# A transformer block in fp32 on one core: one bank of score maxima goes through ScalarE, the row's turn stands between the products, VectorE evicts the outputs

## The edit

The first bank of a step's first half batch is copied by ScalarE from PSUM to a new SBUF tile `early`, ahead of the step's exponentials. VectorE reduces the second bank first and then `early`. The matmul that reuses the first bank waits for the copy, no longer for the reduction. The row's turn moves from ahead of the products to between the two products of a step. VectorE, at the head of a step and ahead of its reductions, makes the two evictions of a finished block.

```diff
+    early = A.sb("early", [128, 512])
...
+    s_cp = A.sem("cp")
...
             if kind == "st":
                 e.wait_ge(s_p, n + 1)
+            elif kind == "mx" and n % 4 == 0:
+                e.wait_ge(s_cp, n // 4 + 1)
             elif kind == "mx":
-                e.wait_ge(s_mx, n + 1)
+                e.wait_ge(s_mx, n if n % 4 == 1 else n + 1)
...
             for u in s.units[1:2]:
                 score_max(*u)
+            if s.now is not None:
+                products(2 * s.now)
             if s.late is not None:
                 max_rows(s.late, s.slot)
+            if s.now is not None:
+                products(2 * s.now + 1)
             if s.turn is not None:
                 turn(s.turn, s.turned)
-            if s.now is not None:
-                for q in range(2):
-                    products(2 * s.now + q)
...
-            for a in range(2):
-                col = k % 2 * 2 + a
-                e.wait_ge(s_s, 2 * (n - THERE) + a + 1)
-                e.tensor_reduce(mx[:, k // 2, col:col + 1], bank(slots[a])[:, :], AX.X, ALU.max).then_inc(s_mx, 1)
+            m, c = 2 * (n - THERE), k % 2
+            for a in (0, 1) if c else (1, 0):
+                src = bank(slots[a])[:, :]
+                if c or a:
+                    e.wait_ge(s_s, m + a + 1)
+                else:
+                    e.wait_ge(s_cp, m // 4 + 1)
+                    src = early[:, :]
+                col = 2 * c + a
+                e.tensor_reduce(mx[:, k // 2, col:col + 1], src, AX.X, ALU.max).then_inc(s_mx, 1)
...
         for s in plan:
+            if s.block is not None:
+                i = s.block % 2
+                e.wait_ge(s_pv, 8 * (s.block + 1))
+                if s.block > 1:
+                    e.wait_ge(s_oc, s.block - 1)
+                e.tensor_copy(oa[i][:, :], op[64:64 + VW, :]).then_inc(s_oa, 1)
+                e.tensor_copy(ob[i][:, :], op[0:VW, :]).then_inc(s_oa, 1)
             if s.hb == 0:
                 tile.low(e)
...
     def scalar(e):
+        def first_out(n, slot, _):
+
+            m = 2 * (n - THERE)
+            e.wait_ge(s_s, m + 1)
+            if m:
+                e.wait_ge(s_mx, m - 2)
+            e.activation(early[:, :], bank(slot)[:, :], ACT.Copy).then_inc(s_cp, 1)
+
...
         for s in plan:
-            if s.block is not None:
-                i = s.block % 2
-                e.wait_ge(s_pv, 8 * (s.block + 1))
-                if s.block > 1:
-                    e.wait_ge(s_oc, s.block - 1)
-                e.activation(oa[i][:, :], op[64:64 + VW, :], ACT.Copy).then_inc(s_oa, 1)
-                e.activation(ob[i][:, :], op[0:VW, :], ACT.Copy).then_inc(s_oa, 1)
             if s.hb == 0:
                 tile.evict(e)
+            for u in s.units[0:1]:
+                first_out(*u)
             for x, *slots in s.scores:
                 for a in range(2):
                     exps(x + a, slots[a])
```

## What the kernel has to compute

```python
ada = silu(c) @ W_ada + b_ada          # shift, scale, gate for both halves
h = modulate(layernorm(x), shift_msa, scale_msa)
q, k, v = split(h @ W_qkv + b_qkv)     # 16 heads, D = 36
scores = einsum('blhd,bmhd->bhlm', q * D ** -0.5, k)
o = einsum('bhlm,bmhd->blhd', softmax(scores), v)
x = x + gate_msa * (o @ W_proj + b_proj)
h = modulate(layernorm(x), shift_mlp, scale_mlp)
x = x + gate_mlp * (gelu(h @ W_fc1 + b_fc1) @ W_fc2 + b_fc2)
```

## Baseline

| | before |
|---|---|
| median of 3 runs | 3410.93 us (3408.7 to 3413.32) |
| profiled execution, its time | 3409.07 us |
| its span in the profile | 3407.3 us |
| granted TensorE clock, mean | 0.998 |
| TensorE matmul busy | 3364.8 us (99%) |
| VectorE busy | 1985.1 us (58%) |
| ScalarE busy | 1581.9 us (46%) |
| GpSimd busy | 358.7 us (11%) |

### One profiled run, no edit

The page is one execution under the profiler, slowest core; times in us unless marked ns, Lnnn a source line. Parts: engine busy times, 40 slices in busy tenths (PEclk is TensorE's granted clock), DMA queues, the critical chain, the costliest instruction groups (busy, mean ns, idle before and its releaser), DMA issues. The chain is left out here.

```text
span 3407.3 us, 51541 instructions
## 1 busy us (share of the span) xinstructions
PE 3364.8 (99%) x19303; PEld 2198.4 (65%) x19303; DVE 1985.1 (58%) x3754; ACT 1581.9 (46%) x2933; POOL 358.7 (11%) x284
## 2 busy tenths in 40 slices
PE   9999999999999999999999999999999999999999
PEld 7888744444444444444444444447988889898988
DVE  6445477777777777777777777775643333423332
ACT  3322366666666666666666666665531111212120
POOL 0000000111100000010000000014610101000000
PEclk9999999999999999999999999999999999999999
DMA  7553432423223232222313223225751213321211
GB/s 230 177 181 134 153 70 45 82 53 71 61 44 73 42 74 43 59 60 44 76 42 65 52 49 68 42 71 161 265 166 51 80 51 98 121 83 45 79 52 53
DMA packets 145159, 295.28 MB, mean 87 GB/s; under 512 B 22079, under 2 KB 45119, under 8 KB 137998
## 3 DMA queue, kind: packets, MB, share of 16 engines
q1 hardware_dynamic: 144910, 291.99, 32.0%
HBM read 192.95 MB, written 97.26 MB: 85 GB/s over the span
## 5 line engine op out<-in xcount | busy, mean ns | idle before, releaser
L1295 DVE TENSOR_REDUCE q_mx<-b_st 128x1 f32<-128x512 f32 x2016 | 1251.5, 682 | 532.0 <-PE b_st L1230 532.0
L1351 ACT ACTIVATE b_pt<-b_st 128x512 f32<-128x512 f32 x2048 | 1051.6, 597 | 573.7 <-PE b_st L1250 573.7
L1262 PE MATMUL b_op<-b_pt,b_vs 128*37 128x512 f32 x4096 | 1003.1, 600 | 0.4 <-ACT b_ob L1360 0.4
L1262 PEld LDWEIGHTS b_op<-b_pt,b_vs 128*37 128x37 f32 x4096 | 249.5, 113 | 386.2 <-issue 191.1
L2100 PE MATMUL d_pm<-d_vh,d_ah 128*128 128x288 f32 x1152 | 339.4, 295 | 0.4 <-DVE d_al L2138 0.4
L2101 PE MATMUL d_pm<-d_vl,d_ah 128*128 128x288 f32 x1152 | 339.5, 295 | 0.0
L2102 PE MATMUL d_pm<-d_vh,d_al 128*128 128x288 f32 x1152 | 339.3, 295 | 0.0
L1419 POOL TENSOR_TENSOR w_oc<-b_oa,b_ob 37x512 f32<-37x512 f32 x127 | 160.8, 1266 | 1580.6 <-ACT b_ob L1360 1574.5
L1230 PEld LDWEIGHTS b_st<-q_hh,b_qa 36*128 36x128 f32 x1024 | 142.4, 184 | 255.2 <-DVE q_mx L1295 147.1
L1230 PEld LDWEIGHTS b_st<-q_ks,q_qs 36*128 36x128 f32 x992 | 138.1, 185 | 250.8 <-DVE q_mx L1295 144.7
L1230 PE MATMUL b_st<-q_hh,b_qa 36*128 36x512 f32 x1024 | 273.6, 470 | 0.6 <-DVE q_mx L1295 0.5
(11 more groups left out here) (410 smaller groups left out, 4629.7 us busy)
## 6 DMA issues: line engine op xcount, KB each, us to landing
qkh<-a_th SPq DMA_DIRECT2D x72, 256.0 KB, 2.0
qkl<-a_tl SPq DMA_DIRECT2D x72, 256.0 KB, 2.3
d_yi<-y SPq DMA_DIRECT2D x64, 288.0 KB, 3.0
n_oi<-hw SPq DMA_DIRECT2D x12, 1024.0 KB, 5.8
vd<-a_vx SPq DMA_DIRECT2D x8, 1184.0 KB, 6.6
b_vs<-vd SPq DMA_DIRECT2D x32, 296.0 KB, 6.8
a_x<-in_x SPq DMA_DIRECT2D x8, 1152.0 KB, 6.8
q_qs<-qkh SPq DMA_DIRECT2D x32, 288.0 KB
```

The lines of the kernel that those rows point to most:

```text
L1262: ins = e.matmul(op[64 * a:64 * a + VW, :], vs[h % 2][:, j + 8 * a, :], pt[g % NP][:, a * 512:a * 512 + 512], start=j == 0, stop=j == 7)
L1295: e.tensor_reduce(mx[:, k // 2, col:col + 1], bank(slots[a])[:, :], AX.X, ALU.max).then_inc(s_mx, 1)
L1351: e.activation(pt[g % NP][:, a * 512:a * 512 + 512], bank(k)[:, :], ACT.Exp, scale=SCALE).then_inc(s_p, 1)
```

## A guess before measuring

TensorE's chain in attention, with one wait for the first bank's release, was taken as the bound. About 58 us from the copy and 30 from the row's turn, evictions uncharged, made minus 88 us: 3323 us, range 3285 to 3370.

## Timing with the edit

The edit saved 3.1% of the run time.

| | before | after |
|---|---|---|
| median | 3410.15 us (3408.7 to 3413.32) | 3303.53 us (3299.94 to 3306.24) |
| ratio to before, 95% interval | | 0.9685 (0.9669 to 0.9702) |
| span of the profiled execution | 3407.3 us | 3298.2 us |
| granted TensorE clock, mean | 0.998 | 0.999 |
| TensorE matmul busy | 3364.8 us | 3279.3 us |

The kernel became 106.6 us faster, at the same clock, although both VectorE and ScalarE work longer. The timeline of the kernel after shows four steps of attention; in it L1234 is the matmul for maxima, L1239 the row's turn, L1266 the products. The columns are start and length in us, engine, line, and in brackets the idle time before with what ended it.

The account below looks back on a forecast made before the run.

Parts of the forecast that it names:

- What bounds the kernel: Attention steps: TensorE never rests long, but one weight load waits for VectorE's first reduction; all products queue behind it.
- The copy's worth in each step: First bank's release by ScalarE instead of VectorE: 0.09 to 0.14 us in each of 504 steps, about 58 us.
- The 0.09: First bank's release: ScalarE takes 595 ns for 512 columns against VectorE's 682, so it comes 0.09 us sooner.
- The part for ScalarE starting sooner behind TensorE: First bank's release: a few hundredths of a us more if ScalarE starts sooner behind TensorE than VectorE does.
- The row's turn: Every fourth attention step: its wait for VectorE's second reduction should go, 0.24 us x 127, about 30 us.
- The evictions at no charge: One step in four: evictions add about 1.3 us to VectorE but should end before the products start; nothing charged.
- the path to slower: 128 blocks: evictions delay products some 0.5 us each, late exponentials hold the copy; near 3440 us, chance of slower 0.09.

## Review

### Why the prediction was right, and which term was too small

**The main cause of the gain.** The forecast was 3323 us, 88 below the kernel before; 3303.5 was measured, 107 below. Attention's step was held up by one wait: the matmul into the last bank for maxima reuses the bank that the same step's first matmul filled, and could not load its weights before that bank had been read. ScalarE's copy lets go of it 0.15 us sooner in the step (load at 1.19 instead of 1.34 us), and an ordinary step falls from 3.62 to 3.46 us. That is 0.16 us in each of the 504 steps that have such a copy, 81 us; another 28 us come from the row's turn, which no longer waits for VectorE. That it is this release, and not ScalarE's part or the new places, was shown by shortening VectorE's first reduction to 128 columns in the kernel before (384 columns left out), with nothing copied or moved: 3297.7 us, against 3303.5 with the change and 3410 before. The opposite also held: with the evictions put ahead of that reduction on VectorE and no copy, the release came later, one step in four grew from 3.62 to 4.45 us, and the kernel took 3517.2 us.

**What bounds the kernel: right.** The prediction named that bank's release as the one wait in a step that TensorE otherwise fills. The run with the shorter reduction confirms it: with the evictions and the turn in their old places an ordinary step takes 3.47 us there, as it does with the whole change (3.46).

**The copy's worth in each step: right in kind, too small.** The forecast put the earlier release by ScalarE's copy at 0.09 to 0.14 us a step, about 58 us in all; the trace shows 0.16 us (3.62 to 3.46), 0.16 x 504 = 81 us. This term is what the forecast's sum lacked. The 0.09 was the difference of durations alone, and it stood: 597 ns against 682. The part for ScalarE starting sooner behind TensorE, put at a few hundredths, was undersized: ScalarE's copy starts 0.54 us after the step's first weight load, VectorE's reduction started 0.60 after it, so that 0.06 us comes on top. The two make the 0.15 us by which the load moved. The Trainium skill, page "Perfetto Trace Analysis", section "Optimizing Scalar/DVE Operations", puts the overhead of access to PSUM at about 125 ns for VectorE and about 51 ns for ScalarE. The traces agree with its direction in the start alone, where ScalarE is 0.06 us ahead; in the durations no such overhead shows.

The durations differ for another reason, by an estimate from two sizes of each. ScalarE's copy took 597 ns for 512 columns and 277 for 128, VectorE's reduction 682 and 291. A column then costs ScalarE 0.83 ns and VectorE 1.02, which makes the whole 0.085 us and a little more, and what does not grow with the columns is about 170 ns for ScalarE and 161 for VectorE.

**How much was there to take: not asked, and worth asking.** With ScalarE copying only 128 of the 512 columns (the rest left over from the first half batch), the two weight loads of the last pair for maxima go together and the step is still 3.45 us (3299.5 us in all). The forecast counted what the copy saves and not what the wait held. The 0.14 us that still stood between those loads after the change looked like 71 us more, and was nearly all slack. The wait held some 0.17 us, and the copy took about 0.16 of it.

**The row's turn: right in size, and one cause served twice.** The row's turn is the matmul with the identity in every fourth step. The prediction said 0.24 us in each of 127 steps, 30 us, from the place between the products and from the bank being reduced first. The row's surcharge over an ordinary step fell from 0.44 to 0.22 us (4.06 - 3.62, 3.68 - 3.46), 28 us. Either part alone removes the wait: with only the turn moved, the row's step fell from 4.06 to 3.83 us, and with the turn put back ahead of the products in the changed kernel, it stayed at 3.67 and the kernel at 3299.2 us. Within the change, the place of the turn adds nothing that was measured. With only the turn moved the whole kernel gained 21 us where its steps give 29: its profiled execution was 28.8 us ahead until close to the end of attention, and lost part of it in a wait of 1.87 us for VectorE there and in two stretches at the lower of TensorE's two clock levels (1.2 GHz), some 6 us right behind that wait and 3.4 us after attention. Why that wait grew is open.

**The evictions at no charge: right, but only together with the copy.** The prediction charged nothing for moving the two evictions of a finished block to VectorE, as they should end before the products start. VectorE ends its second eviction 0.08 us before the products load, and with a handover of 0.05 us that was close. That step takes 3.45 us like the others, so the path to slower that was named (products behind the evictions, a copy held by late exponentials, 3440 us) did not open; the copy found ScalarE idle for 0.9 us and more. The move has a reason of its own: with the evictions left on ScalarE, the copy waits behind them, that step takes 4.14 us, and the kernel 3385.7 us, so 82 of the 107 us are lost. Without the copy the move costs 107 us. The copy and the move of the evictions are one change; neither is to be judged alone.

### What to carry to other kernels

Where banks go round in a ring, look for the load that reuses a bank filled in the same step, and ask which single read lets go of it: its end counts, and the busy share of the engine says nothing of it (VectorE was idle 42% of the span and held TensorE up). Put the read that frees the bank first on whichever engine is free at that moment, and keep other work of that engine out from ahead of it. The Trainium skill, page "Perfetto Trace Analysis", section "Optimizing Scalar/DVE Operations", says that where Scalar or Vector are not saturated but cause bubbles elsewhere, instructions may be broken up so that work is done sooner; the run with the first reduction cut to 128 columns (291 instead of 682 ns, with 384 columns left out) shows what an earlier release is worth, while a reduction split in two was not tried.

### What was not expected of the hardware

- A gap between two weight loads of a pair need not be time lost: with the loads 0.14 us apart the products' load came 1.63 us into the step, and with both loads together 1.60 us. With 0.29 us between them, as in the kernel before, it came at 1.77.
- Reading SBUF instead of PSUM hardly shortened VectorE's reduction of 512 columns: 674 against 682 ns.
- A copy of 128 columns by ScalarE took 277 ns, one of 512 columns 597 ns; VectorE's reductions took 291 and 682 ns. A quarter of the columns thus took 46% and 43% of the time.
- With the evictions on ScalarE, its copy started 0.49 us after the start of an eviction of 0.59 us ahead of it, while that eviction had started 0.62 us after the one before. Lengths in a queue of ScalarE can overlap in the profile, but do not always.
